# Row-by-row reads of source rows on the sync engine: eleven columns instead of seven, with byte offsets from VectorE

## What was changed

`ROWED` becomes the blocks 6, 10, ..., 46, eleven columns, so that the 128 rows of one column are spread over four iterations instead of six (32 rows in each instead of 21 or 22). In iteration 16 of the stage before, VectorE multiplies the eleven columns of row numbers by 512 into `ocol`, and SP copies these byte offsets instead of the row numbers to the one partition that its registers are loaded from. A register load takes 32 values into newly allocated registers, where it took 16 into the same ones each time; `snap` is called with `donate=True`, and the source of the row's DMA is a flat view of bytes indexed by the offset. The two destination buffers, the semaphores and the bytes of a row stay.

```diff
             sp.wait_ge(sc_rows, ITS + 1)
+            sp.wait_ge(ms_offsets, 1)
-                for k, n in enumerate(ROWED):
-                    j = blk(n) * G4 + LANE
-                    sp.dma_start(srow[:, k * P:(k + 1) * P], gidx[:, j, 0:1]).then_inc(ld_srow, 16)
+                for k in range(len(ROWED)):
+                    sp.dma_start(srow[:, k * P:(k + 1) * P], ocol[:, k:k + 1]).then_inc(ld_srow, 16)
...
+                if it == WIDE:
+                    first = blk(ROWED[-1]) * G4 + LANE
+                    nc.vector.tensor_scalar(ocol[:, ::-1], gidx[:, first::G4 * SPAN, 0][:, 0:len(ROWED)], float(ROWB), None,
+                                            ALU.mult).then_inc(ms_offsets, 1)
...
-        ROWED = range(9, ITS - 2, 6)
+        ROWED = range(6, ITS - 2, 4)
-        LOADED = 16
-        srow = BD[0:1, 11136:11136 + len(ROWED) * P].bitcast(I32)
+        LOADED = 32
+        ROWB = 4 * D
+        srow = BD[0:1, 9216:9216 + len(ROWED) * P].bitcast(I32)
+        ocol = BD[:, 11136:11136 + len(ROWED)].bitcast(I32)
+        flat = halves.bitcast(U8).rearrange("n c -> (n c)").rearrange("(o c) -> o c", o=1)
+        ms_offsets = sem("ms_offsets")
...
-            regs = [sp.alloc_register(f"row{n}") for n in range(LOADED)]
+            regs = []
...
                         if r % LOADED == 0:
+                            regs[:] = [sp.alloc_register(f"row{k}_{r + n}") for n in range(LOADED)]
                             sp.load(regs, srow[:, k * P + r:k * P + r + LOADED])
-                        row = sp.snap(regs[r % LOADED], min_val=0, max_val=2 * (N - 1))
-                        sp.dma_start(XR2[k % 2][r:r + 1, :], halves[bass.ds(row, 1), :]).then_inc(ld_r[k % 2], 16)
+                        at = sp.snap(regs[r % LOADED], donate=True, min_val=0, max_val=2 * (N - 1) * ROWB)
+                        sp.dma_start(XR2[k % 2][r:r + 1, :].bitcast(U8), flat[:, bass.ds(at, ROWB)]).then_inc(ld_r[k % 2], 16)
```

More of the change, by code:

```diff
@@ L19 @@
 I32 = mybir.dt.int32
+U8 = mybir.dt.uint8
 ALU = mybir.AluOpType
```

## The computation

```python
h = jnp.maximum(_layernorm(x), 0.0)
row, col = src, dst
bond_weights = jax.nn.sigmoid(bond_emb @ Wa + ba)
messages = jnp.concatenate([h[row], h[col], bond_emb], axis=-1)
messages = (jax.nn.relu(messages @ W1 + b1) @ W2 + b2) * bond_weights
x = x + jax.ops.segment_sum(messages, row, num_segments=N)
```

## Baseline

| | |
|---|---|
| time, median of 3 runs | 1658.32 us (1654.22 to 1660.42) |
| profiled execution | 1655.06 us, its span 1653.3 us |
| TensorE, VectorE, ScalarE, GpSimd busy | 70%, 70%, 47%, 67% |
| GpSimd in 1300 to 1400 us | 81.01 of 100 us busy, in 63 instructions |
| granted TensorE clock in 1300 to 1400 us | 0.94 of full speed |
| DMA share in 1300 to 1400 us | 0.37, at 52 GB/s |

### Its profile

The page is one execution under the profiler, slowest core; times in us unless marked ns, Lnnn a source line. Parts: engine busy times, 40 slices in busy tenths (PEclk is TensorE's granted clock), DMA queues, the critical chain, the costliest instruction groups (busy, mean ns, idle before and its releaser), DMA issues.

```text
span 1653.3 us, 24442 instructions
## 1 busy us (share of the span) xinstructions
PE 1152.9 (70%) x6191; PEld 872.6 (53%) x6191; DVE 1164.6 (70%) x3818; ACT 781.4 (47%) x2040; POOL 1114.5 (67%) x985
## 2 busy tenths in 40 slices
PE   2677777777777668455554535977778888887785
PEld 1466556555655546444444433644455556655564
DVE  3777777777777778967767774865566777775681
ACT  1577777776777677545544541322222222221231
POOL 6366666666666663267766755778788888887785
PEclk9977877797778888767767765988899998988897
DMA  4466666566666665445444432333333333333332
GB/s 125 124 197 190 198 207 197 183 197 191 204 194 196 196 197 164 125 142 162 149 142 154 147 116 60 51 55 51 53 53 51 51 53 53 49 52 53 51 44 27
DMA packets 181796, 202.74 MB, mean 123 GB/s; under 512 B 24777, under 2 KB 134225, under 8 KB 181657
## 3 DMA queue, kind: packets, MB, share of 16 engines
q1 hardware_dynamic: 123711, 129.49, 24.2%
q0 software_dynamic: 56272, 71.16, 22.6%
q10 hardware_dynamic: 1674, 0.53, 0.2%
HBM read 90.62 MB, written 109.66 MB: 121 GB/s over the span
## 4 chain that ended last, share of the span: by engine, by line
DVE 27%; SPq 20%; PE 19%; issue 15%; another core or an unknown queue 8%; ACT 7%; POOL 3%; DMA 1%; DVEq 0%; POOLq 0%; ACTq 0%
SPq L1232 12%; PE bank L852 4%; DVE H L952 3%; PE bank L836 3%; SPq L1230 3%; PE bank L849 3%; PE bank L855 3%; DVE BD L577 3%; SPq L1231 3%; DVE st L539 2%; POOL out_dram L1266 2%; DVE st L1004 2%; DVE BD L997 2%; ACT BD L775 2%
## 5 line engine op out<-in xcount | busy, mean ns | idle before, releaser
L1172 POOL DMA_INDIRECT out_dram<-BD,BS x196 | 207.5, 1059 | 147.9 <-DVE BD L1001 88.6
L1252 POOL DMA_INDIRECT XE<-out_dram,gidx x189 | 188.3, 996 | 60.4 <-issue 55.2
L1119 PE MATMUL bank<-BD 128*128 128x128 f32 x392 | 113.3, 383 | 144.8 <-DVE BD L997 82.3
L1266 POOL DMA_INDIRECT out_dram<-BS,sx x100 | 159.7, 1597 | 46.7 <-issue 42.7
L775 ACT ACTIVATE BD<-BD,nmr,rstd 128x128 f32<-128x128 f32 x392 | 170.9, 485 | 30.9 <-DVE nmr L560 20.1
L1266 POOL DMA_INDIRECT out_dram<-TS,sx x96 | 154.3, 1607 | 40.7 <-issue 33.6
L836 PE MATMUL bank<-ident,BD 128*128 128x128 f32 x588 | 125.9, 329 | 78.8 <-DVE BD L553 63.1
L1119 PEld LDWEIGHTS bank<-BD 128*128 128x128 f32 x392 | 89.2, 278 | 155.7 <-issue 155.7
L849 PE MATMUL bank<-wes,TS 128*128 128x132 f32 x392 | 117.0, 387 | 77.6 <-issue 45.9
L852 PE MATMUL bank<-wls,TS 128*128 128x128 f32 x784 | 152.0, 328 | 26.0 <-ACT TS L786 13.4
L178 POOL DMA_INDIRECT XE<-in_x_dram,gidx x104 | 107.1, 1030 | 80.6 <-DVE BD L577 48.4
(11 more groups left out here) (237 smaller groups left out, 3113.4 us busy)
## 6 DMA issues: line engine op xcount, KB each, us to landing
out_dram<-BD SPq DMA_DIRECT2D x96, 512.0 KB
BD<-out_dram SPq DMA_DIRECT2D x896, 0.5 KB
base_rows<-BD SPq DMA_DIRECT2D x49, 256.0 KB
BD<-base_rows SPq DMA_DIRECT2D x49, 256.0 KB
H<-BD SPq DMA_DIRECT2D x49, 256.0 KB
XN<-in_x_dram SPq DMA_DIRECT2D x13, 512.0 KB
BD<-bond_rows SPq DMA_DIRECT2D x49, 128.0 KB
bond_rows<-in_edge_attr_dram SPq DMA_DIRECT2D x50, 125.0 KB
```

Of the source, the lines that this page charges most:

```text
L1119: nc.tensor.matmul(ps[6][:, 0:D], DG[u][:, c, :], BS4[u][:, c, :], start=first, stop=final, skip_group_check=True)
L1172: pool.indirect_dma_start(out, bass.IndirectOffsetOnAxis(sidx[:, it * G4 + c:it * G4 + c + 1], 0), RO4[u][:, c, :], None, bounds_check=lim ...
L1252: pool.indirect_dma_start(XS4[u][:, c, :], None, halves, bass.IndirectOffsetOnAxis(gidx[:, j, 0:1], 0), bounds_check=None, oob_is_err=Fals ...
L1266: pool.indirect_dma_start(halves, bass.IndirectOffsetOnAxis(sx[:, (u + 1) % 4, c:c + 1], 0), UPD[u][:, c * D:(c + 1) * D], None, bounds_ch ...
```

## Timing with the edit

The kernel now needs 2.9% more time.

| | before | after |
|---|---|---|
| time, median of 10 runs each | 1657.67 us (1651.37 to 1664.74) | 1706.49 us (1701.03 to 1712.05) |
| ratio after / before, 95% interval | | 1.0293 (1.0271 to 1.0315) |
| span of the profiled execution | 1653.3 us | 1697.5 us |
| rows issued by SP | 896 | 1408 |
| first to last row issued | 1010.9 to 1577.3 us | 1002.2 to 1634.8 us |

The account below looks back on a forecast made before the run. The prediction took the sync engine and GpSimd to bound the message stage almost evenly, the sync engine slightly slower. Gathers saved 4 us and the shorter wait 5 us: 1658 - 4 - 5 = 1649 us, range 1637 to 1669.

Parts of the forecast that it names:

- the sync engine and GpSimd bound the message stage almost evenly: Message stage before the change: GpSimd takes 12.6 us per iteration, the sync engine 13.5 us for 21.3 rows, so slightly slower.
- a row would cost 0.39 us and the sync engine would just keep up: Row issue on the sync engine: 0.228 + 0.077 + 0.085 = 0.39 us, 32 rows an iteration, against GpSimd's mean 12.3 us.
- The gap that it kept for each row, 85 ns: Row issue on the sync engine: gaps and slow phases of about 0.085 us per instruction, kept once per row.
- one mean gap of 0.254 us per row: Part of the old 0.632 us per row that medians left unexplained: gaps and slow phases over three instructions.
- the slow stretches might be a share of time and not of instructions: Sync engine's row issue: 0.42 to 0.43 us per row, it paces the stage, about 1668 us; slower by over 0.5%: chance 0.23.
- four fewer gathers give back 4 of 5 us: GpSimd in the message stage: four gathers at 1.28 us, 5 us in all, come back nearly whole, counted as 4 us.
- the late column of before was worth about 5 us: TensorE's 9.8 us wait for late rows in the message stage: about half comes back, counted as 5 us.

## Review

### Why the prediction was wrong

The main cause of the measured outcome: the sync engine has 32 rows to issue in each iteration of the message stage, needs 14.4 us for them (32 x 0.449), and the iteration lasts about 12.7 us when GpSimd paces it. Issuing the rows took 633 us where the first 44 iterations, over which they are spread, took 554.5 us without that load (in the run with half as many DMAs), and TensorE waited 84.1 us in ten waits for the late columns. With half as many DMA instructions for the same number of rows and bytes, the kernel ran at 1.002 (0.9991 to 1.0049) of the time before. With the same eleven columns and 1408 DMAs, but three instructions for each row as before and loads of 16, it took 1848.56 us in one run. (These runs were on another chip, on which the kernel before takes 1633.75 us, 215 us less.) So the loss is the issue on the sync engine. It is smaller than the 78 us by which 633 exceeds 554.5, because rows are issued ahead of their use: the last one came 94.3 us before the end in the run with half as many DMAs and 62.7 us before it in the kernel after.

**That the sync engine and GpSimd bound the message stage almost evenly** was right. GpSimd's 12.7 to 12.8 us for an iteration of four adds and four gathers stands in all traces, and the sync engine's 13.5 us of before made a last column late. In one trace of the kernel before the chain of waits that ended last runs through the sync engine for 20% of the span, in another for 0% and through GpSimd for 14%, and the message stage differs by 6.7 us between them.

**That a row would cost 0.39 us and the sync engine would just keep up** is the step that failed; it measured 0.449 us. The forecast took the move (one register instruction before each DMA) to be gone, but one move per row stayed and costs 58 ns from start to start. The gap that it kept for each row, 85 ns, was too large for the gap behind the DMA, which is 36 ns, and a load of 32 came to 65 ns per row and not 77. So the steady cost came out right by luck, by errors that cancel: 0.322 us for a row and 0.065 us for its share of a load of 32 are 0.387 us. Even so, 32 rows at 0.39 us are 12.5 us, already above the 12.3 us that the forecast gave GpSimd. What was left out is what lies around the rows: the bond load of every iteration with the waits around it, 22 us in all, and above all the slow stretches, in which an instruction takes about 0.7 us, 68 us in all. The prediction had put both into one mean gap of 0.254 us per row and kept a third of it, as though they came with each instruction and went with it. Counted apart: steady rows 453, loads 89, bond loads 22, together 564 us, which is already more than the 554.5 us available. There was no slack to hold the other 68 us.

**That the slow stretches might be a share of time and not of instructions, or that one register instruction per row might stay,** was named as the way to the other side, at 0.42 to 0.43 us per row and 1668 us. The register instruction did stay. The mechanism named there was the right one, late columns with the sync engine pacing the stage; its size was too small, since 0.449 us per row moves the last row 57.5 us later in the trace (1577.3 to 1634.8 us), and only 13.3 us of that come back because one block less follows it (76.0 us from the last row to the end before, 62.7 after). Neither rule of the slow stretches holds for all runs. With seven columns they add up to 97 us with three instructions to a row and 66 us with two, as if they went by instructions; with eleven columns to 69 us with three and 68 us with two, as if they did not. Nor are they a fixed share of time: of the time in which the sync engine was not waiting they are 13 to 18% in the runs in which it kept up or nearly so, and 9 to 11% in those in which the others waited for it.

**That four fewer gathers give back 4 of 5 us** was wrong, independently of the sync engine. A gather is worth 1.3 us only where GpSimd paces the iteration, which it does from iteration 16 on; only two more iterations than before are shorter in that part, 2.6 us, and 0.5 us is saved by a gather ahead of it. When the eleven columns came in time, the ratio to the kernel before was 1.002 (0.9991 to 1.0049), whose lower end is 1.5 us, so hardly more than that can have come back.

**That the late column of before was worth about 5 us** is not borne out. With the new way to issue and the old seven columns the wait was gone, and the time was 1.0001 (0.9971 to 1.003) of that before. No trace of the kernel before was taken on that chip; in two other traces of it the message stage differs by 6.7 us, so what the lateness costs is not the same every time.

The Trainium skill says in "DMA: Bandwidth & Descriptors", section "Issuing engines are not separate DMA queues", that issuing from several engines at once saves only the sequencer's time to start the DMA, "which is usually small relative to the DMA itself". This case is one where it is not small: a row's DMA instruction takes 228 ns and the next row starts 0.322 us after this one did, while in 1400 to 1430 us of the kernel after the 418 packets of that hardware queue took 3.7% of 16 engines' time, 42 ns each on average. Here the issuing is the bound. The Trainium skill's page "Perfetto Trace Analysis", section "DMA Instruction — HWDGE (DVE, Sync)", says that the recorded span of such an instruction is the sequencer's own, and that the movement of data is not in it; the trace agrees, since with 228 ns for the DMA the next instruction starts 36 ns after its end.

What stays open is what causes the slow stretches. In some traces they come together with VectorE's carried sums over the node rows: with half as many DMAs, those and the products of bonds next to them cover about two thirds of the time of the instructions that took over 0.5 us from start to start, and a fifth of the rest. But in the kernel after they cover only 28% and 22%, and in its stretch from 1003 to 1018 us the slow instructions run on while VectorE is busy for 4.7 us of 15. No run here separates the two.

### What to carry to other kernels

When work moves from one engine to another, add up the receiving engine's whole period, with its loads, its other duties and its slow spells as separate sums, and compare that with the period it must fit in; below it the move is free, above it the excess adds up turn by turn as soon as the lead with which the work is issued is used up. A mean cost that holds such spells must not be scaled with the number of instructions unless a trace shows that they go with it. And a saving on the pacing engine counts only in the part of the stage where it does pace.

### What the runs showed of the hardware

- A DMA of the sync engine for one 512-byte row takes 228 ns of its time, and one that writes the same row into two partitions 237 ns: the second row was nearly free.
- A load of 16 registers from SBUF took 1.20 to 1.23 us, one of 32 took 2.07 us: by these two about 0.37 us and 53 ns for each value.
- For stretches of up to some 15 us most instructions of the sync engine took about 0.7 us, register moves of normally 29 ns among them; over the message stage that added 60 to 97 us to its issuing: 97 and 66 us with three and two instructions for each of 896 rows, 69 and 68 us with three and two for each of 1408.
